# Attention sums repacked by DMAs instead of TensorE transposes, with output projection and routing moved four slots later

## The chip, the cores and the metric

The kernel runs on one core of a Trainium2 chip. The metric is the device time of one execution in microseconds, the median of three runs.

## What is computed

A gated block of a transformer on x of shape (16, 512, 256). A causal self attention and a cross attention to 64 context rows, 16 heads of 16 each, are added, projected by Wp and gated; a layer of 16 experts (15 with weights, one that passes its row on), two of which are chosen per row, and a shared part with a convolution follow. Only the first half bears on the change:

```python
y = jnp.einsum('bhqk,bhkd->bhqd', jax.nn.softmax(att, axis=-1), v)
...
y = y + jnp.einsum('bhqk,bhkd->bhqd', jax.nn.softmax(attc, axis=-1), vc)
y = y.transpose(0, 2, 1, 3).reshape(x.shape[0], T, C)
return y @ Wp + bp
```

All of it is computed in float32, with scores from three-part bf16 splits.

## The kernel before

The attention stage works on 16 batches of 512 rows, one after the other, in software pipelined bodies: "first" for batch 0, fourteen "mid" bodies, "last", and "post". A mid body does three things at once: the scores, exponentials and value products of batch b, the projections and maxima of batch b + 1, and the output projection and routing of batch b - 1. The expert stage follows behind "post".

A body has two halves, c = 0 and c = 1, of eight heads each. A half begins with four projections of the next batch; between them stand six units of row maxima. Then come 24 slots, written (c, k). Each slot issues on TensorE a score unit of half c (`score_unit`; groups g = 0 and g = 1 of twelve, names X, A, B, C), at some slots the value products of a group (`pv_cross_products`, `pv_self_products`), and whatever the tables put beside it (`besides`): units of maxima (`max_unit`) of the other half, transposes of split maxima ("mT"), value projections ("v", "vc"), output projections ("wp"), turned rows for the router ("rT"), its logits ("rl") and ranks ("rk"). `PREV_UNITS`, `CUR_UNITS`, `NEXT_UNITS` and `ROUTE_STEPS` are these tables, written by hand; every engine walks through them in the same order, so they set the order of the work on all of them.

PSUM (the accumulation memory): three banks go round for results that ScalarE takes (`claim_s`) and three for those that VectorE takes (`claim_v`). TensorE waits for the bank that was filled three units before. So it is never more than three units ahead of either engine.

Value products give unnormalised outputs in `pv_cross` ("x") and `pv_self` ("s"): 32 partitions for each of four heads, 16 of outputs and one of the row sums of the exponentials, over 512 rows. The softmax is finished thus:

- ScalarE copies each bank to `usum` (`unnormalised`, line 835).
- TensorE turns it, four transposes of 128x128 a bank (`transpose_sums`, line 1345): eight banks a batch, so 32.
- VectorE takes the reciprocal of the sums (line 1214) and multiplies (`normalise`, line 1216), into `y` or `yc`.
- GpSimd adds the cross part (`add_cross`, line 707).
- TensorE turns `y` again, eight transposes a batch (`transpose_output`, line 1463, slots (0, 1) and (0, 2) of the next body), VectorE copies to `yT` (line 1221), and `output_projection` (line 1472) multiplies by Wp in slots (0, 4) to (0, 7).

Behind the projections VectorE adds the residual (line 1227), takes the statistics (lines 1024 and 1032, "aggregate" in slot (0, 10)), GpSimd raises the variance to the power -0.5 (`route_rstd`, lines 625 and 627), VectorE normalises the rows (line 1040) and runs the routing steps.

GpSimd's order in a mid body: split of the maxima of half 0, group 1 (`split_max`, lines 675 to 682), scatters of routed rows (line 659) with the residual's bias between them (line 729), the low parts of the next batch's splits (`low_parts`, line 712), the causal masks of group 0 (`mask_group`, line 700), `route_rstd`, the split of the maxima of half 1, masks, and so on. The transpose of these maxima on TensorE (line 1326) is in slot (0, 16).

SyncE's (SP's) queue carries the split projections to DRAM and back into the stacked layout of the scores (`write_parts`, `read_stack` by pairs of heads) and the maxima (`max_rows`). ScalarE's queue carries x and the finished rows (`next_rows`, `finished_rows`).

## Time and profile before

| what | us |
|---|---|
| median of 3 runs | 1624.27 |
| lowest, highest | 1623.53, 1635.05 |
| the profiled execution | 1635.24 |
| its span, first to last instruction | 1633.5 |
| busy: TensorE, VectorE, ScalarE, GpSimd | 1498.3, 1185.4, 855.4, 888.8 |
| one middle batch of the attention stage | 71 |
| attention stage with its start and end | about 1180 |

The profiled execution is one execution with the profiler on; its own time is 1.7 us over its span, and 11 us over the median. Times in the rows below count from the start of the span. "busy" is the time in which an engine has at least one instruction at work. In a timeline a row is: start, length, engine, line of the kernel, operation, output<-inputs, and, in brackets, idle time before it and who ended it; a matmul's length runs to its modelled end, so the start of the next row tells what it costs. PE is TensorE, DVE VectorE, ACT ScalarE, POOL GpSimd.

### The profile page before, as it was taken

How to read it: one execution, taken by the hardware profiler on the slowest of the kernel's cores; microseconds unless marked ns; L12 is line 12 of the kernel's file. 1: busy time of each engine (PE TensorE's matmuls, PEld its weight loads, DVE VectorE, ACT ScalarE, POOL GpSimd, SP SyncE). 2: the span in 40 equal slices, each digit the busy share in tenths (PEclk: the TensorE clock that was granted, in tenths of full speed). 3: DMA queues.
4: the chain of work that ended last, by engine and by line, in shares of the span. 5: the costliest groups of instructions: out<-in, count | busy, mean ns of one | idle time of the engine just before them, and what ended most of it. 6: DMA issues, size and time to landing. Idle time of an engine off the chain costs nothing.

```text
span 1633.5 us, 35786 instructions
## 1 busy us (share of the span) xinstructions
PE 1498.3 (92%) x11156; PEld 952.4 (58%) x11219; DVE 1185.4 (73%) x3093; ACT 855.4 (52%) x1823; POOL 888.8 (54%) x1529
## 2 busy tenths in 40 slices
PE   4899999999999999999999999999989888888696
PEld 2456555555655555565555556555547777776574
DVE  5777787878778787877878778788445555554897
ACT  3365665666566666656656665664503233222455
POOL 2244556464655646465564656556444555655673
PEclk8999999999999999999999999999989999999898
DMA  6754544554554455545445555545635664444797
GB/s 168 190 139 122 159 150 143 160 162 146 155 154 138 140 178 149 155 145 166 149 144 175 151 149 153 150 147 184 194 129 172 216 197 146 143 141 131 235 313 232
DMA packets 190613, 268.30 MB, mean 164 GB/s; under 512 B 33048, under 2 KB 136224, under 8 KB 190432
## 3 DMA queue, kind: packets, MB, share of 16 engines
q1 hardware_dynamic: 154208, 196.35, 42.0%
q0 software_dynamic: 12960, 36.51, 6.1%
q10 hardware_dynamic: 23264, 33.19, 6.0%
q8 instruction: 94, 1.54, 0.4%
q14 instruction: 87, 0.71, 0.1%
...
## 4 chain that ended last, share of the span: by engine, by line
PE 70%; DVE 11%; ACT 7%; issue 5%; DMA 3%; POOL 3%; SPq 2%; DVEq 1%; another core or an unknown queue 0%; POOLq 0%; ACTq 0%
PE scalar_bank L1355 10%; PE pv_self L1429 9%; PE scalar_bank L1366 8%; PE vector_bank L1909 7%; PE vector_bank L1403 6%; PE vector_bank L1345 4%; PE vector_bank L1314 4%; PE vector_bank L1472 3%; DVE nmax L1199 3%; PE vector_bank L1400 3%; PE pv_cross L1412 3%; PE vector_bank L1445 2%; ACT q L808 2%; ACT parts L817 2%; PE scalar_bank L1896 2%
## 5 line engine op out<-in xcount | busy, mean ns | idle before, releaser
L1199 DVE TENSOR_REDUCE nmax<-vector_bank 128x1 f32<-128x384 f32 (+4 forms) x832 | 512.4, 641 | 88.9 <-PE vector_bank L1403 84.2
L869 ACT ACTIVATE pt<-scalar_bank 128x512 f32<-128x512 f32 x640 | 355.2, 600 | 222.0 <-PE scalar_bank L1366 217.6
L700 POOL TENSOR_SCALAR_AFFINE_SELECT pt<-pt 128x256 f32<-128x256 f32 (+1 forms) x640 | 229.8, 375 | 216.8 <-ACT pt L869 209.3
L1366 PE MATMUL scalar_bank<-stack 99*64 99x512 bf16 (+4 forms) x1280 | 283.3, 321 | 4.6 <-DMA stack<-max_scratch 2.8
L1403 PE MATMUL vector_bank<-stack 96*128 96x128 bf16 (+3 forms) x1024 | 244.6, 303 | 3.4
L1743 POOL DMA_INDIRECT rows<-pt x142 | 138.1, 972 | 128.5 <-DVE pt L1869 83.0
L1355 PE MATMUL scalar_bank<-xnT,w_qk 128*128 128x512 f32 x384 | 185.1, 607 | 1.1 <-ACT xnT L794 1.1
L1400 PE MATMUL vector_bank<-tri,ident_b 128*128 128x128 bf16 (+2 forms) x641 | 151.6, 237 | 14.8 <-DMA stack<-qk_scratch 10.9
L1429 PE MATMUL pv_self<-pt,vst 128*32 128x512 f32 (+3 forms) x2048 | 161.2, 438 | 0.1
L659 POOL DMA_INDIRECT rows<-xn,slot x128 | 131.8, 1030 | 51.6 <-issue 28.4
L1400 PEld LDWEIGHTS vector_bank<-tri,ident_b 128*128 128x128 bf16 x704 | 67.6, 97 | 151.6 <-DVE nmax L1199 77.3
L1909 PE MATMUL vector_bank<-pt 128*128 128x128 f32 x1136 | 150.1, 275 | 0.4 <-ACT pt L1757 0.4
L712 POOL TENSOR_TENSOR parts<-q,parts 128x1600 bf16<-128x1600 f32 x30 | 97.0, 3233 | 94.9 <-ACT parts L824 94.6
L1366 PEld LDWEIGHTS scalar_bank<-stack 99*128 99x128 bf16 (+1 forms) x1280 | 102.8, 101 | 62.7 <-ACT pt L869 19.8
L1909 PEld LDWEIGHTS vector_bank<-pt 128*128 128x128 f32 x1136 | 138.2, 192 | 0.7 <-ACT pt L1757 0.6
L808 ACT ACTIVATE q<-scalar_bank,bias 128x512 f32<-128x512 f32 (+1 forms) x128 | 75.4, 589 | 107.6 <-PE scalar_bank L1355 104.5
L1403 PEld LDWEIGHTS vector_bank<-stack 96*128 96x128 bf16 x1024 | 96.0, 99 | 51.0 <-issue 25.4
L1757 ACT ACTIVATE pt<-scalar_bank 128x256 f32<-128x256 f32 x142 | 54.7, 386 | 110.4 <-PE scalar_bank L1896 99.3
L1862 DVE TENSOR_TENSOR pt<-pt,vector_bank 128x128 f32<-128x128 f32 x142 | 40.2, 283 | 90.0 <-ACT pt L1764 80.0
L1429 PEld LDWEIGHTS pv_self<-pt,vst 128*32 128x32 f32 x2048 | 52.4, 109 | 83.4 <-issue 62.1
L1355 PEld LDWEIGHTS scalar_bank<-xnT,w_qk 128*128 128x128 f32 x384 | 68.9, 194 | 52.4 <-issue 50.5
L1137 DVE TENSOR_TENSOR q<-q,parts 128x512 f32<-128x512 f32 (+1 forms) x128 | 78.3, 613 | 21.5 <-ACT parts L817 17.3
...
## 6 DMA issues: line engine op xcount, KB each, us to landing
...
pt<-rows SPq DMA_DIRECT2D x16, 1024.0 KB, 6.3
...
xt<-in_x_dram ACTq DMA_DIRECT2D x15, 512.0 KB
```

The costliest lines, as they stand in the source:

```text
L659: pool.indirect_dma_start(out=rows[:, :], out_offset=bass.IndirectOffsetOnAxis(ap=slot[:, i:i + 1], axis=0), in_=src[:, i % QT, :], in_off ...
L700: pool.affine_select(out=v, in_=v, compare_op=ALU.is_ge, fill=0.0, base=0, pattern=pat, channel_multiplier=-1).then_inc(masked, 1)
L808: act.activation(q32[:, cols], bank(kind, ("proj", c, i))[:, 0:cols.stop - cols.start], ACT.Identity, bias=bias[:, 2 * i + c:2 * i + c + 1 ...
L869: act.activation(dst, bank(kind, ("st", c, k))[:, :], ACT.Exp, scale=SCALE).then_inc(scalar_drained, 1)
L1199: dve.tensor_reduce(dst, src, axis=AX, op=ALU.max, negate=True).then_inc(vector_drained, 1)
L1355: last = pe.matmul(ps[:, :], wq[("q", "cq", "k")[i]][:, k, c, :], xnT[:, k, :], start=(k == 0), stop=(k == KC - 1))
L1366: return pe.matmul(out, stack[c][0:rows, head, key0:key0 + nk], stack[c][0:rows, head, q0:q0 + nq], start=True, stop=True, **kw)
L1400: pe.matmul(ps[:, 0:n * w].rearrange("p (h t) -> p h t", t=w)[:, :, qt * P:w], ident_b[:, :], tri[:, 0:n, :], start=True, stop=False, skip ...
L1403: last = pe.matmul(ps[:, i * w:(i + 1) * w], stack[c][0:STACK, h0 + i, qt * P:(qt + 1) * P], stack[c][0:STACK, h0 + i, K0:K0 + w], start=F ...
L1429: last = pe.matmul(pv_self[32 * j:32 * j + 32, kt * P:T], vst[:, kt, c, HEAD_GROUP * g + j, :], src, start=(kt == KT_ORDER[0]), stop=(kt = ...
L1743: pool.indirect_dma_start(out=self.rows[:, :], out_offset=bass.IndirectOffsetOnAxis(ap=self.xg[r][:, self.C:self.C + 1].bitcast(U32), axis=0),
L1909: last = pe.matmul(psGU[q][:, m * P:(m + 1) * P], self.staged[q][:, c, m, :], self.xT[q][:, c, :], start=(c == 0), stop=(c == KC - 1))
```

## The change

The transposes of the sums and of the output go, and DMAs do the repacking. ScalarE copies the banks to `usum` as before. Then, twice for each half (`store_sums`), ScalarE's queue copies the rows of sums into `sums` (64 partitions of 64 numbers for a group) and the whole of `usum` for the group, 512 KB, to DRAM. VectorE inverts `sums` (128x64, `invert_sums`). SP's queue writes the inverses to DRAM (`write_inverse`), reads the outputs back as `packed` (`read_packed`: partition d times 8 plus head, cross and self side by side, 512 KB) and reads the inverses with each row repeated for 16 partitions (`read_inverse`, 512 KB). One multiplication of 128x1024 and one addition of 128x512 give half of `yT`, on GpSimd for half 0 (`first_half_outputs`, at the end of the body) and on VectorE for half 1 (`second_half_outputs`, in slot (0, 7) of the next body, `SUMS_SCALED`). `wp` is loaded in the order of `packed`, in two transfers.

The output projections go from slots (0, 4) to (0, 7) to slots (0, 10) to (0, 13), and the steps behind them follow four or five slots later. `route_rstd` keeps its place on GpSimd, between the masks of group 0 and the split of half 1's maxima, and the transpose of these keeps slot (0, 16).

```diff
-PREV_UNITS = {(0, 1): ("yT", 0), (0, 2): ("yT", 1), (0, 4): ("wp", 0), (0, 5): ("wp", 1), (0, 6): ("wp", 2), (0, 7): ("wp", 3),
-              (0, 17): ("rT", 0), (0, 18): ("rT", 1), (0, 19): ("rT", 2), (0, 20): ("rT", 3), (0, 22): ("rl",), (1, 12): ("rk",)}
...
+PREV_UNITS = {(0, 10): ("wp", 0), (0, 11): ("wp", 1), (0, 12): ("wp", 2), (0, 13): ("wp", 3),
+              (0, 22): ("rT", 0), (0, 23): ("rT", 1), (1, 0): ("rT", 2), (1, 1): ("rT", 3), (1, 2): ("rl",), (1, 16): ("rk",)}
...
+ROUTE_STEPS = {(0, 11): ("stats", 0), (0, 12): ("stats", 1), (0, 13): ("stats", 2), (0, 14): ("stats", 3), (0, 15): "aggregate",
+               (0, 19): "normalise", (1, 3): "max", (1, 4): "shift", (1, 6): "sum",
...
+ROUTE_EXP = (1, 5)
+SUMS_INVERTED = (1, 13)
+SUMS_SCALED = (0, 7)
...
+            def read_packed(s, c):
+
+                n = normalised(s, c)
+                for g in range(2):
+                    sp.wait_ge(sums_stored[c][g], 16 * (s + 1))
+                if n > 1:
+                    sp.wait_ge(y_added, YADD.credit + n - 1)
+                rows = uscr[c].rearrange("g (j r) w t -> g j r (w t)", r=32)[:, :, 0:D, :]
+                sp.dma_start(packed[:, :, :].rearrange("p w t -> p (w t)"),
+                             rows.rearrange("g j d x -> d (g j) x")).then_inc(packed_in, 16)
...
+            def write_inverse(s, c):
+
+                n = normalised(s, c)
+                sp.wait_ge(sums_inverted, n)
+                if n > 2:
+                    sp.wait_ge(inverse_in, 16 * (n - 2))
+                sp.dma_start(iscr[c].rearrange("h w (k i) -> (h w k) i", i=SUM_RUN), sums[c][:, :]).then_inc(inverse_stored, 16)
...
+            def read_inverse(s, c):
+
+                n = normalised(s, c)
+                sp.wait_ge(inverse_stored, 16 * n)
+                if n > 1:
+                    sp.wait_ge(scaled, n - 1)
+                rows = iscr[c].rearrange("h w t -> h (w t)").unsqueeze(0).to_broadcast([D, HU, 2 * T])
+                sp.dma_start(inverse[:, :, :].rearrange("p w t -> p (w t)"), rows).then_inc(inverse_in, 16)
...
+                if prev:
+                    write_inverse(b - 1, 1)
+                    read_packed(b - 1, 1)
+                    read_inverse(b - 1, 1)
                 if cur:
                     max_rows(kind, b, 0, 1)
...
                         if pair == 2:
+                            if cur:
+                                read_inverse(b, 0)
                             max_rows(kind, b, 0, 0)
                         read_stack(kind, b, 1, pair)
+                        if pair == 0 and cur:
+                            write_inverse(b, 0)
+                            read_packed(b, 0)
...
+            def first_half_outputs(kind, b):
+
+                n = normalised(b, 0)
+                pool.wait_ge(packed_in, 16 * n)
+                pool.wait_ge(inverse_in, 16 * n)
+                pool.sem_inc(passed, 1)
+                pool.tensor_tensor(packed[:, :, :], packed[:, :, :], inverse[:, :, :], ALU.mult).then_inc(scaled, 1)
+                if PARTS[kind][0]:
+                    pool.wait_ge(vector_filled, VU.upto(kind, b, ("wp", QT - 1)))
+                pool.wait_ge(scaled, n)
+                pool.sem_inc(passed, 1)
+                pool.tensor_tensor(yT[:, 0, :], packed[:, 0, :], packed[:, 1, :], ALU.add).then_inc(y_added, 1)
...
                     mask_group(kind, b, 1, 1)
+                    first_half_outputs(kind, b)
...
+            def store_sums(kind, b, c, g):
+
+                act.wait_ge(pv_drained, PV.upto(kind, b, ("s", c, g)))
+                if b > 0:
+                    act.wait_ge(inverse_stored, 16 * normalised(b - 1, c))
+                act.dma_start(sums[c][64 * g:64 * g + 64, :], usum_all[D:P:32, 2 * g:2 * g + 2, :].rearrange("j w t -> j (w t)")
+                              ).then_inc(sums_in[c], 16)
+                if b > 0:
+                    act.wait_ge(packed_in, 16 * normalised(b - 1, c))
+                act.dma_start(uscr[c, g], usum_all[:, 2 * g:2 * g + 2, :]).then_inc(sums_stored[c][g], 16)
...
                         unnormalised(kind, b, "s", c, 0)
                         if c == 1:
                             unnormalised(kind, b, "x", 1, 1)
+                            store_sums(kind, b, 1, 0)
                             unnormalised(kind, b, "s", 1, 1)
+                            store_sums(kind, b, 1, 1)
...
+            def invert_sums(s, c):
+                dve.wait_ge(sums_in[c], 32 * (s + 1))
+                dve.reciprocal(sums[c][:, :], sums[c][:, :]).then_inc(sums_inverted, 1)
+
+            def second_half_outputs(s):
+                n = normalised(s, 1)
+                dve.wait_ge(packed_in, 16 * n)
+                dve.wait_ge(inverse_in, 16 * n)
+                dve.tensor_tensor(packed[:, :, :], packed[:, :, :], inverse[:, :, :], ALU.mult).then_inc(scaled, 1)
+                dve.wait_ge(scaled, n)
+                dve.tensor_tensor(yT[:, 1, :], packed[:, 0, :], packed[:, 1, :], ALU.add).then_inc(y_added, 1)
...
             def output_projection(kind, b, t):
                 if t == 0:
-                    pe.wait_ge(vector_drained, VU.upto(kind, b, ("yT", KC - 1)))
+                    pe.wait_ge(y_added, YADD.upto(kind, b, 1))
...
-                if prev:
-                    for w in ("x", "s"):
-                        transpose_sums(kind, b, 1, 1, w)
```

The inversion of half 1 stands on VectorE behind the first subtraction of the next body, that of half 0 in slot (1, 13). Group 0 of half 0 is stored after the exponential of slot (1, 0), group 1 after that of slot (1, 9).

The first place is TensorE in slots (0, 1) to (0, 7) of the first middle body. "stack" rows into scalar_bank are scores, those into vector_bank with "tri,ident_b" maxima. Before:

```order
L1463 MATMUL vector_bank<-ident,y 128x128 x4
L1366 MATMUL scalar_bank<-stack 128x512
L1463 MATMUL vector_bank<-ident,y 128x128 x4
L1326 MATMUL vector_bank<-ident_b,mparts 96x128
L1366 MATMUL scalar_bank<-stack 128x384
L1366 MATMUL scalar_bank<-stack 128x128
L1400 MATMUL vector_bank<-tri,ident_b 128x128
L1403 MATMUL vector_bank<-stack 128x512
L1366 MATMUL scalar_bank<-stack 128x512
L1400 MATMUL vector_bank<-tri,ident_b 128x128
L1403 MATMUL vector_bank<-stack 128x512
L1472 MATMUL vector_bank<-w_p,yT 128x256 x2
```

And now, from the same score unit on:

```order
L1413 MATMUL scalar_bank<-stack 128x512
L1381 MATMUL vector_bank<-ident_b,mparts 96x128
L1413 MATMUL scalar_bank<-stack 128x384
L1413 MATMUL scalar_bank<-stack 128x128
L1447 MATMUL vector_bank<-tri,ident_b 128x128
L1450 MATMUL vector_bank<-stack 128x512
L1413 MATMUL scalar_bank<-stack 128x512
L1447 MATMUL vector_bank<-tri,ident_b 128x128
L1450 MATMUL vector_bank<-stack 128x512
L1413 MATMUL scalar_bank<-stack 128x384
L1413 MATMUL scalar_bank<-stack 128x128
L1413 MATMUL scalar_bank<-stack 128x256 x2
```

The output's transposes and the projections are gone from here; scores and maxima follow each other directly.

The second place is VectorE before the copy of half 1's turned maxima (mT), slots (0, 8) to (0, 16). Before:

```order
L1199 TENSOR_REDUCE nmax<-vector_bank 128x4
L1032 BN_AGGR mv<-stats 128x2 x4
L1199 TENSOR_REDUCE nmax<-vector_bank 128x2 x2
L1199 TENSOR_REDUCE nmax<-vector_bank 128x1 x2
L1040 TENSOR_SCALAR xn<-xr,mv,rstd 128x256 x4
L1199 TENSOR_REDUCE nmax<-vector_bank 128x1 x2
L1203 COPY mT<-vector_bank 96x128
```

And now:

```order
L1286 TENSOR_TENSOR xr<-vector_bank,xr 128x256
L1089 BN_STATS stats<-xr 128x6
L1264 TENSOR_REDUCE nmax<-vector_bank 128x1
L1089 BN_STATS stats<-xr 128x6
L1264 TENSOR_REDUCE nmax<-vector_bank 128x1
L1097 BN_AGGR mv<-stats 128x2 x4
L1264 TENSOR_REDUCE nmax<-vector_bank 128x1
L1268 COPY mT<-vector_bank 96x128
```

The aggregate (BN_AGGR) stands one maximum ahead of that copy now, where six reductions and the normalisation of the rows stood between them.

The third place is GpSimd from the end of one middle body into the next. Before:

```order
L700 AFFINE_SELECT pt<-pt 128x2x128 x2
L675 CAST mparts<-nmax 128x32
L677 TENSOR_TENSOR mres<-nmax,mparts 128x32
L680 CAST mparts<-mres 128x32
L682 TENSOR_TENSOR mparts<-mres,mparts 128x32
L633 IOTA xn 128x4
L659 DMA rows<-xn,slot 145152x264
L707 TENSOR_TENSOR y<-y,yc 128x4x64
L659 DMA rows<-xn,slot 145152x264 x2
L707 TENSOR_TENSOR y<-y,yc 128x4x64
L729 TENSOR_TENSOR xr<-xr,bpg 128x256 x4
```

And now:

```order
L744 AFFINE_SELECT pt<-pt 128x2x128 x2
L753 TENSOR_TENSOR packed<-packed,inverse 128x1024
L758 TENSOR_TENSOR yT<-packed 128x512
L719 CAST mparts<-nmax 128x32
L721 TENSOR_TENSOR mres<-nmax,mparts 128x32
L724 CAST mparts<-mres 128x32
L726 TENSOR_TENSOR mparts<-mres,mparts 128x32
L677 IOTA xn 128x4
L703 DMA rows<-xn,slot 145152x264 x3
L778 TENSOR_TENSOR xr<-xr,bpg 128x256 x4
```

Two small additions left, and the two instructions of half 0's outputs came in ahead of the split.

## Rows read from the trace of the kernel before

**Rows 1.** Windows: one middle batch; length, busy (instructions) by engine, clock, DMA share, GB/s
```profile
839.00:910.00 71.00, 69.05 (x566) 40.63 (x569) 57.02 (x155) 43.92 (x86) 41.51 (x81) 1.00 0.54 159
```

**Rows 2.** Groups by line, TensorE: busy, mean ns | idle before, releaser
```profile
L1345 PE MATMUL vector_bank<-ident,usum 128*128 128x128 f32 x512 | 79.6, 284 | 6.7 <-DVE nmax L1199 5.7 <-ACT usum L835 0.6 <-issue 0.2
...
L1463 PE MATMUL vector_bank<-ident,y 128*128 128x128 f32 x128 | 19.9, 279 | 9.7 <-DVE nmax L1199 8.8 <-POOL y L707 1.0
```

**Rows 3.** Timeline of TensorE, one middle batch
```profile
840.15 1.04 PE L1345 MATMUL vector_bank<-ident,usum 128*128 128x128 f32 x8
841.03 1.92 PE L1355 MATMUL scalar_bank<-xnT,w_qk 128*128 128x512 f32 x4
...
850.88 0.66 PE L1463 MATMUL vector_bank<-ident,y 128*128 128x128 f32 x4 [0.62 <-DVE nmax L1199]
...
852.96 1.03 PE L1472 MATMUL vector_bank<-w_p,yT 128*128 128x256 f32 x4
853.83 0.38 PE L1366 MATMUL scalar_bank<-stack 99*128 99x384 bf16 x2
...
858.32 0.39 PE L1366 MATMUL scalar_bank<-stack 99*128 99x384 bf16 x2
...
864.76 0.22 PE L1326 MATMUL vector_bank<-ident_b,mparts 128*96 128x128 bf16 x1
...
883.43 0.23 PE L1326 MATMUL vector_bank<-ident_b,mparts 128*96 128x128 bf16 x1 [0.46 <-DVE nmax L1199]
...
907.38 0.66 PE L1345 MATMUL vector_bank<-ident,usum 128*128 128x128 f32 x4
```

**Rows 4.** Timeline of ScalarE, start of the same batch
```profile
840.53 0.38 ACT L794 ACTIVATE xnT<-scalar_bank 128x256 f32<-128x256 f32 x1
...
850.01 0.58 ACT L869 ACTIVATE ct<-scalar_bank 128x512 f32<-128x512 f32 x1
...
851.63 1.75 ACT L869 ACTIVATE pt<-scalar_bank 128x512 f32<-128x512 f32 x3
```

**Rows 5.** Timeline of VectorE, the same batch
```profile
844.62 1.19 DVE L1137 TENSOR_TENSOR q<-q,parts 128x512 f32<-128x512 f32 x1
...
846.87 0.68 DVE L1137 TENSOR_TENSOR q<-q,parts 128x512 f32<-128x512 f32 x1
...
850.13 0.23 DVE L1137 TENSOR_TENSOR q<-q,parts 128x64 f32<-128x64 f32 x1 [0.32 <-ACT parts L817]
...
860.40 0.37 DVE L1032 BATCH_NORM_AGGREGATE mv<-stats 128x2 f32<-128x6 f32 x4
...
886.77 0.50 DVE L1069 TENSOR_TENSOR prob<-prob,z 128x64 f32<-128x64 f32 x1
```

**Rows 6.** Timeline of GpSimd, the same batch
```profile
851.97 3.23 POOL L712 TENSOR_TENSOR parts<-q,parts 128x1600 bf16<-128x1600 f32 x1
...
863.33 0.31 POOL L682 TENSOR_TENSOR mparts<-mres,mparts 128x32 bf16<-128x32 f32 x1
...
883.95 3.23 POOL L712 TENSOR_TENSOR parts<-q,parts 128x1600 bf16<-128x1600 f32 x1 [4.77 <-ACT parts L824]
```

**Rows 7.** Durations of like operations: by source line (min/median/max ns), and groups by line
```profile
L2184 DVE TENSOR_TENSOR yT<-yT,pt x2: 1215/1220/1225, 1530.0 to 1531.2; 128x1024 f32<-128x1024 f32 x2
...
L2138 POOL TENSOR_TENSOR stack<-stack,pt 128x1024 f32<-128x1024 f32 x4 | 10.3, 2565 | 21.0 <-ACT pt L2077 20.8
...
L1214 DVE RECIPROCAL recip_s<-vector_bank 128x16 f32<-128x16 f32 x64 | 16.3, 255 | 54.5 <-PE vector_bank L1345 37.8 <-issue 16.6
```

**Rows 8.** DMA issues: count, KB each, median us to landing
```profile
x<-xr ACTq DMA_DIRECT2D x15, 512.0 KB, 3.7
```

**Rows 9.** Timeline and DMA issues, end of the attention stage
```profile
1174.69 1.85 PE L1345 MATMUL vector_bank<-ident,usum 128*128 128x128 f32 x12
...
1180.29 3.69 PE L1472 MATMUL vector_bank<-w_p,yT 128*128 128x256 f32 x16 [0.99 <-issue]
...
stack<-L_ffn_expert_down_w_dram SPq DMA_DIRECT2D x1, 1024.0 KB, 8.6
```

147 lines of the change are left out of this document (51 added, 96 removed).

## The prediction

> **What bounds the kernel now.** I read three views in this order. The first is the busy time of each engine over one batch of the attention stage [rows 1]. In its 71.0 us TensorE is busy 69.05 us, VectorE 57.0, ScalarE 43.9 and GpSimd 41.5. So TensorE's stream of instructions is the bound, VectorE follows at 80%, and a batch gets shorter only if TensorE issues less and doesn't wait instead. Second come the groups by line [rows 2]: what the change takes from TensorE. Third are the timelines of the four engines in one batch [rows 3 to 6]: who is how far ahead of whom. Below, t is the time since the end of the last value product of the batch before: the transposes behind it start at 907.38, so the same place one period earlier is 836.4.
>
> **What goes from TensorE.** 32 transposes of the sums (512 in all) and 8 of the output (128) leave every batch [rows 2]. By busy time they are 79.6/16 + 19.9/16 = 6.2 us; by the clock eight in a row take 840.15 to 841.03, 0.11 each, so 40 are 4.4 us. I take 5.3, the middle. With them goes TensorE's own idle time before them, (6.7 + 9.7)/16 = 1.0 us, nearly all for banks that VectorE hadn't drained; one is the 0.62 at 850.88 [rows 3]. The 0.46 at 883.43 goes too, since the work around it moves. Together 6.8 us a batch: if nothing came in their place, 15 to 16 batches would give some 100 us.
>
> **What comes in their place, step by step.** (a) The start of a batch. Eight transposes cover the last copies of the turned input on ScalarE: the last one ends at 840.91 [rows 4], and the first projection starts at 841.03 [rows 3], 0.88 after the inputs were turned. Without the cover TensorE waits those 0.88 less what little it had spare: 0.8 us. The two transfers that ScalarE now issues before these copies cost it little, since one full-size transfer is issued while activations go on.
>
> (b) The first slots of half 0. The exponentials start at 850.01 behind the splitting of the projections [rows 4], and follow at 0.5 us each. A slot of TensorE without an output projection takes 0.45, and TensorE may be three score banks ahead. Today four projections of 0.87 (852.96 to 853.83) stand in slots 4 to 7 and fill that time; the change puts them into slots 10 to 13. Slot 10 begins at t = 21.9 now (858.32) [rows 3]. Less all that is removed or moved before it (0.5, 0.9, 1.2, 0.6 and 3.4) plus (a) it could begin at 16.1. But exponentials begin at t = 13.6 less 0.5 = 13.1, and the bank of slot 10 is free after nine more of them and two parts: 17.8. Wait: 1.7.
>
> (c) VectorE in slot 7. The product of 128x1024 is 1.22 us [rows 7] and the sum of 128x512 about 0.7, if the port is free. VectorE reaches its slots' first maximum after the subtraction at 850.13 (t = 13.7, then 13.2) [rows 5]. Seven reductions and copies, these two and the next one make the first bank free at 19.6, and the output projection wants it at 18.3. Wait: 1.3, of which 0.3 comes back since projections now fill small gaps in slots 10 to 13.
>
> (d) The statistics of the routing. They follow the projections: "aggregate" stands in slot (0, 15) instead of (0, 10). On GpSimd the power stands ahead of the split of the maxima of half 1, and TensorE turns these in slot (0, 16), as before. Today the aggregate runs at 860.40 [rows 5], power and split are done by 863.64 [rows 6], 2.9 after the aggregate's end; TensorE comes at 864.76 [rows 3]. After the change the aggregate ends some 1.5 after TensorE leaves slot 15 and the split 2.9 later, while slot 16 gives TensorE 2.1 us of work. Wait: 2.3, the largest single one, and it is on TensorE in every batch that has a batch before it.
>
> (e) The router. Turned rows 2 and 3 and the logits move into the first slots of half 1, where VectorE still subtracts; the logits come one slot after the last turned row instead of two. I sum 1.3 us of waiting there, and 0.4 at the end of half 0.
>
> (f) The rest of half 1. The reciprocals of 128x64 are new. 16 columns take 0.25 us [rows 7], so 64 take between that and four times as much: 0.6 us. With routing steps four slots later VectorE is 93% busy there: 0.4. The last value product waits for the copy that the transposes hid: 0.3.
>
> Sum: 0.8 + 1.7 + 1.0 + 2.3 + 1.7 + 0.7 = 8.2 given back for 6.8 freed: +1.4 us a batch.
>
> (g) The port of VectorE and GpSimd. A VectorE product of two inputs in SBUF is held up while GpSimd runs one: the subtraction at 844.62 takes 1.19, its like at 846.87 0.68; the product of only 64 columns at 886.77 takes 0.50, and ends just after GpSimd's 3.23 us instruction of 883.95 [rows 5, 6]. The products of slot 7 run at t = 17 to 19. GpSimd's own one of 3.23 starts at t = 15.6 today (851.97, right behind its scatters) [rows 6]. It now has first the outputs of half 0 (2.6 and 1.3 us by its own rate [rows 7], less the two adds of 0.7 that go), so I work it out at 17.3, give or take 1. Bounds: 0 if it starts behind the second product, 2.7 if it slips between the two. I take 0.6, by the nearest row (a loss of 0.5). The Trainium skill says in its page "SBUF — State Buffer", "Who interferes with whom", that such a product and a GpSimd instruction that reads SBUF exclude each other for the whole instruction. The trace agrees at 886.77; by that rule the whole upper bound is due if they meet, which is the third rival.
>
> **Transfers.** Each batch adds two writes and one read of 512 KB per half, a broadcast read of 512 KB, and the small ones: about 4.2 MB on 11.3 (159 GB/s by 71 us). A transfer of 512 KB lands in 3.7 us [rows 8]. For half 1 I get: inverted at t = 9, written 11, read back 16, wanted at 17. That hides, with 1 us to spare. For half 0 they land at the end of the masks. SP's queue waits for an inversion between the stack's pairs 0 and 1 of half 1, which are wanted only in the next batch. GpSimd's late split parts make the stacks of half 0 land at t = 36.5, wanted at 37.3. I count 0, at worst 1 us.
>
> **Edges.** The first batch has transposes and no routing: -2. The fourteen middle ones: +1.4 + 0.6 = +2.0 each, +28. The last one 0. Behind it nothing hides the new path: today the projections start 5.6 us after the last value product (1174.69 to 1180.29) [rows 9]. Now it is copy, small transfer, inversion, write, broadcast read, two products: 0.9 + 2 + 0.7 + 2 + 3.7 + 2 = 11.3 less what TensorE saves, so at least +3; with the experts' weights ahead in SP's queue (8.6 us for 1 MB [rows 9]) up to +12. I take +6.
>
> Sum: -2 + 28 + 0 + 6 = +32 us. The profiled execution took 1635.24 (span 1633.5), so the like of it would take 1667. It lies 11 us above the median of 1624.27; on the median I forecast 1656.
>
> **The rivals.** First: the freed time mostly stays (faster). If VectorE and ScalarE keep up better than I think, so that only (a) and (d) stand, a batch gets 6.8 - 3.1 = 3.7 shorter: -52 over fourteen, -2 + 6 at the edges, so 1576. For it: TensorE is the bound and waits only 1.5 us of a batch for others now. Against: the exponentials' pace of 0.5 and the moved projections are in the rows.
>
> Second: (a) to (d) stand and (e) and (f) vanish, since VectorE catches up during (d): +5.8 - 6.8 = -1.0 a batch, -14 + 4 = 1614, no change that can be told. For it: VectorE is idle 14 of 71 us.
>
> Third: full exclusion at the port, +1.4 + 2.7 = +4.1 a batch: 57 + 4, so 1685. For it: GpSimd's start at 17.3 lies inside the window. It decides if that instruction starts between t = 15 and 18.3. Against: one late transfer for half 0 moves it out.
>
> **How the numbers follow.** A measurement of this kernel can tell 1% (16 us) from no change. My forecast 0.50 (1656; its own range 1636 to 1682), first rival 0.20, second 0.18, third 0.12. Faster by over 1% (under 1608) takes the first rival and a little of the second: 0.22. Within 1% (to 1640) takes most of the second and the lower edge of the forecast: 0.26. Slower 0.52. The range 1598 to 1690 cuts off most of the first rival and the outer part of the third.
>
> **What would show it.** Right: a period of 73 us in the windows; TensorE's busy time near 64 of it; a wait of some 2 us before the transpose of the maxima, released by GpSimd; waits of the output projection for VectorE's sum; waits of the first projection for the copies. Wrong: a period under 70, or the maxima's transpose without a wait (my order of aggregate, power and split would not bind). If the product in slot 7 takes over 2 us, the third rival is at work; if stacks or the inverses are what is waited for, it is the transfers, which I count as hidden.

## The result and the profile after

The changed kernel takes 1781.37 us (median of ten runs, 1774.35 to 1788.48) beside 1625.11 us of the kernel before: a ratio of 1.096, 95% interval 1.0927 to 1.0993. It is slower, and by some 156 us instead of the forecast 32. The forecast 1656 and its whole range miss it.

The page of the profiled execution (1790.05 us), its busy times and the granted clock in 40 slices:

```profile
span 1788.3 us, 34467 instructions
PE 1524.2 (85%) x10516; PEld 924.7 (52%) x10579; DVE 1145.8 (64%) x2869; ACT 852.3 (48%) x1823; POOL 908.2 (51%) x1497
PEclk8998989899898988999899989989877999999898
```

The last row is the one to see. A 9 stands for 0.90 and more, and the kernel before has it in nearly all of its slices; here every second slice or so is at 8 tenths, through the attention stage, which is the left three quarters of the row. One middle batch of the kernel before had 1.00 [rows 1]. Below it are two neighbouring batches of the changed kernel, then three short stretches within the first of them (length, busy and instructions of TensorE, its weight loads, VectorE, ScalarE, GpSimd; granted clock, DMA share, GB/s):

```profile
929.34:1007.96 78.62, 69.88 (x523) 38.28 (x528) 54.21 (x141) 43.82 (x87) 43.02 (x79) 0.93 0.68 193
1007.96:1089.93 81.97, 72.51 (x524) 39.65 (x528) 54.94 (x141) 43.67 (x87) 41.35 (x78) 0.90 0.62 181
...
947.70:951.00 3.30, 3.27 (x11) 2.48 (x12) 1.63 (x4) 0.60 (x1) 3.27 (x2) 0.51 0.21 76
961.00:964.50 3.50, 3.50 (x22) 1.79 (x24) 2.27 (x5) 2.41 (x5) 1.74 (x6) 0.52 0.97 286
981.00:986.00 5.00, 5.00 (x33) 1.77 (x33) 1.07 (x4) 2.01 (x4) 1.74 (x4) 0.66 0.29 99
```

TensorE issues 40 transposes less in a batch and is nevertheless busy 69.9 to 72.5 us of it, where it was 69.05 [rows 1]. In each of the three stretches it has work all the time and does it at, or near, the lower of its two levels (1.2 instead of 2.4 GHz). Such a stretch of 3.3 us at 0.51 holds what 1.7 us hold at full clock.

What comes ahead of each stretch is in TensorE's timeline of the same batch, with the rows in between left out. A bracket is the idle time ahead of the row, and what ended it:

```profile
930.53 1.98 PE L1402 MATMUL scalar_bank<-xnT,w_qk 128*128 128x512 f32 x4 [0.64 <-ACT xnT L842]
939.44 0.39 PE L1413 MATMUL scalar_bank<-stack 99*128 99x512 bf16 x1 [0.38 <-ACT q L856]
940.22 0.39 PE L1413 MATMUL scalar_bank<-stack 99*128 99x384 bf16 x2 [0.33 <-ACT ct L928]
941.19 0.23 PE L1447 MATMUL vector_bank<-tri,ident_b 128*128 128x128 bf16 x1 [0.58 <-DVE nmax L1264]
947.73 2.04 PE L1510 MATMUL vector_bank<-w_p,yT 128*128 128x256 f32 x4 [2.60 <-DVE nmax L1264]
950.63 1.17 PE L1510 MATMUL vector_bank<-w_p,yT 128*128 128x256 f32 x4
956.64 1.71 PE L1476 MATMUL pv_self<-pt,vst 128*32 128x512 f32 x16
960.87 0.23 PE L1381 MATMUL vector_bank<-ident_b,mparts 128*96 128x128 bf16 x1 [2.19 <-issue]
961.25 0.63 PE L1450 MATMUL vector_bank<-stack 96*128 96x512 bf16 x1
965.18 0.38 PE L1450 MATMUL vector_bank<-stack 96*128 96x512 bf16 x1
967.49 0.44 PE L1487 MATMUL vector_bank<-ident,xn 128*128 128x128 f32 x2 [0.27 <-DVE nmax L1264]
977.91 0.44 PE L1487 MATMUL vector_bank<-ident,xn 128*128 128x128 f32 x2 [0.64 <-DVE nmax L1264]
979.26 1.93 PE L1492 MATMUL vector_bank<-router_w,xT 128*128 128x16 f32 x16 [0.42 <-DVE xT L1113]
981.42 3.07 PE L1476 MATMUL pv_self<-pt,vst 128*32 128x512 f32 x16
```

The brackets are the steps (a) to (e) of the prediction, nearly all in place and size; the wait of (c) varies, from 2.15 to 4.61 over 13 batches (mean 3.1). The pairs of like work show the clock: the first output projection takes 2.04 and the next 1.17; a product of 96x512 takes 0.63 at 961.25 and 0.38 at 965.18; 16 value products take 3.07 behind the logits where such a group took 1.71 at 956.64, in an undisturbed stretch. What stands ahead of the three stretches is a wait of 2.60, a wait of 2.19, and 1.06 us of waits followed by the narrow products of the router.

On VectorE and GpSimd, the product and sum of slot 7 and the chain of step (d):

```profile
945.03 1.23 DVE L1278 TENSOR_TENSOR packed<-packed,inverse 128x1024 f32<-128x1024 f32 x1 [1.29 <-DMA inverse<-inverse_scratch]
946.29 0.69 DVE L1280 TENSOR_TENSOR yT<-packed 128x512 f32<-128x512 f32 x1
...
948.41 3.23 POOL L763 TENSOR_TENSOR parts<-q,parts 128x1600 bf16<-128x1600 f32 x1
958.16 0.23 POOL L669 TENSOR_SCALAR rstd<-mv 128x4 f32<-128x4 f32 x1 [3.38 <-DVE mv L1097]
958.48 1.05 POOL L671 TENSOR_TENSOR rstd<-rstd,half 128x4 f32<-128x4 f32 x1
960.52 0.24 POOL L726 TENSOR_TENSOR mparts<-mres,mparts 128x32 bf16<-128x32 f32 x1
```

VectorE waited for the inverses; GpSimd's long instruction began only behind both products, so they took 1.23 and 0.69, as if alone. The transfers of that path, from SyncE's timeline and the table of DMA issues (KB, median us to landing):

```profile
936.47 0.36 SPq L493 DMA_DIRECT2D inverse_scratch<-sums  x1
939.96 0.52 SPq L502 DMA_DIRECT2D inverse<-inverse_scratch  x1
...
inverse<-inverse_scratch SPq DMA_DIRECT2D x32, 512.0 KB, 5.4
```

The 32 KB of inverses took 3.5 us from the issue of their write to the issue of the read that waits for it (936.47 to 939.96; 2.3 to 5.3 in other middle batches), and the broadcast read 5.4.

Behind the last batch, TensorE's last value products (they end at 1314.46) and its output projection:

```profile
1312.10 2.36 PE L1476 MATMUL pv_self<-pt,vst 128*32 128x512 f32 x32 [0.56 <-ACT usum L883]
...
1337.52 6.63 PE L1510 MATMUL vector_bank<-w_p,yT 128*128 128x256 f32 x16 [14.84 <-DVE yT L1280]
```

The output projection starts 23.1 us behind the last value product instead of 5.6, and takes 6.63 instead of 3.69 [rows 9].

In all the tables below the period is measured from the start of one batch's turning of its inputs to the next, as a mean of the 13 such intervals between the 3rd and the 16th, all in the attention stage. The tail is what follows the 16th: the last middle batch, the last batch, the router behind it and the experts.

| kernel | period, us | TensorE busy | clock | tail, us |
|---|---|---|---|---|
| before | 71.28 | 69.31 | 1.00 | 580.8 |
| changed | 80.42 | 71.29 | 0.91 | 619.0 |

So of the 154.8 us between the two spans, 13 x 9.14 = 118.8 lie in these intervals and 38.2 in the tail; the front is 2.3 shorter. The last value product of all comes 23.2 us later after the 16th start than it did (two batches, 11.6 each); the path behind it is 17.5 longer and the output projection 2.9; all that follows it took 5.4 less. In that last part, whose code is nearly the same in every kernel here, the executions profiled for this document took between 436 and 450 us, so a tail is known to some 10 us only.

### The profile page after: what moved, and what is told of

Its sections match the earlier page's. It is cut to its first block and busy times, and to the rows that moved or that the text cites. A ratio compares the mean times of both kernels' runs of the same rounds, so it can differ in the third digit from the quotient of the medians.

```text
span 1788.3 us, 34467 instructions
## 1 busy us (share of the span) xinstructions
PE 1524.2 (85%) x10516; PEld 924.7 (52%) x10579; DVE 1145.8 (64%) x2869; ACT 852.3 (48%) x1823; POOL 908.2 (51%) x1497
## 5 line engine op out<-in xcount | busy, mean ns | idle before, releaser
L928 ACT ACTIVATE pt<-scalar_bank 128x512 f32<-128x512 f32 x640 | 350.3, 605 | 370.8 <-PE scalar_bank L1413 367.1
L1413 PE MATMUL scalar_bank<-stack 99*64 99x512 bf16 (+4 forms) x1280 | 305.5, 344 | 15.8 <-ACT ct L928 5.2
L1450 PE MATMUL vector_bank<-stack 96*128 96x128 bf16 (+3 forms) x1024 | 260.0, 317 | 7.2 <-issue 3.8
L1768 POOL DMA_INDIRECT rows<-pt x142 | 138.4, 975 | 125.8 <-DVE pt L1894 80.4
L1402 PE MATMUL scalar_bank<-xnT,w_qk 128*128 128x512 f32 x384 | 183.1, 601 | 10.1 <-ACT xnT L842 10.1
L1476 PE MATMUL pv_self<-pt,vst 128*32 128x512 f32 (+3 forms) x2048 | 187.1, 495 | 4.1 <-ACT usum L883 4.1
L1447 PE MATMUL vector_bank<-tri,ident_b 128*128 128x128 bf16 (+2 forms) x641 | 156.8, 245 | 20.0 <-DMA stack<-qk_scratch 10.7
L703 POOL DMA_INDIRECT rows<-xn,slot x128 | 141.1, 1103 | 59.9 <-issue 31.4
L1413 PEld LDWEIGHTS scalar_bank<-stack 99*128 99x128 bf16 (+1 forms) x1280 | 108.1, 107 | 110.9 <-issue 47.1
L1510 PE MATMUL vector_bank<-w_p,yT 128*128 128x256 f32 x256 | 93.5, 505 | 64.2 <-DVE nmax L1264 49.3
L856 ACT ACTIVATE q<-scalar_bank,bias 128x512 f32<-128x512 f32 (+1 forms) x128 | 75.4, 589 | 100.1 <-PE scalar_bank L1402 92.0
L1476 PEld LDWEIGHTS pv_self<-pt,vst 128*32 128x32 f32 x2048 | 57.5, 119 | 101.5 <-issue 71.9
L1510 PEld LDWEIGHTS vector_bank<-w_p,yT 128*128 128x128 f32 x256 | 60.6, 258 | 76.2 <-DVE yT L1280 67.1
```

Of the source, the lines that this page charges most:

```text
L703: pool.indirect_dma_start(out=rows[:, :], out_offset=bass.IndirectOffsetOnAxis(ap=slot[:, i:i + 1], axis=0), in_=src[:, i % QT, :], in_off ...
L928: act.activation(dst, bank(kind, ("st", c, k))[:, :], ACT.Exp, scale=SCALE).then_inc(scalar_drained, 1)
L1402: last = pe.matmul(ps[:, :], wq[("q", "cq", "k")[i]][:, k, c, :], xnT[:, k, :], start=(k == 0), stop=(k == KC - 1))
L1413: return pe.matmul(out, stack[c][0:rows, head, key0:key0 + nk], stack[c][0:rows, head, q0:q0 + nq], start=True, stop=True, **kw)
L1447: pe.matmul(ps[:, 0:n * w].rearrange("p (h t) -> p h t", t=w)[:, :, qt * P:w], ident_b[:, :], tri[:, 0:n, :], start=True, stop=False, skip ...
L1450: last = pe.matmul(ps[:, i * w:(i + 1) * w], stack[c][0:STACK, h0 + i, qt * P:(qt + 1) * P], stack[c][0:STACK, h0 + i, K0:K0 + w], start=F ...
```

## The experiments

Two theories. The first: each place where TensorE stands idle or does thin work costs itself and, behind it, a stretch at the lower clock. The rival: the waits cost only themselves, and the matmuls are slow for the sake of the added transfers, or the repacking loses in some other way. Results in the order of the argument; ratios are to the kernel before, with their 95% intervals.

| kernel | median, us | ratio (interval) | profiled, us | period | TensorE busy | clock | tail |
|---|---|---|---|---|---|---|---|
| f3 late order alone | 1746.72 | 1.0764 (1.0735, 1.0793) | 1752.96 | 79.33 | 73.09 | 0.95 | 593.1 |
| g1 one wait in the kernel before | 1662.46 | 1.0250 (1.0225, 1.0275) | 1661.73 | 73.95 | 70.28 | 0.98 | 572.9 |
| g2 the same wait, filled | 1652.31 | 1.0179 (1.0161, 1.0196) | 1652.05 | 73.24 | 71.52 | 1.00 | 572.5 |
| g3 24 narrow products | 1737.21 | 1.0706 (1.0684, 1.0728) | 1736.15 | 79.40 | 77.69 | 0.95 | 576.5 |
| h3 8 narrow products | 1653.53 | 1.0197 (1.0168, 1.0225) | 1653.83 | 73.43 | 71.59 | 0.99 | 572.0 |
| f1 changed, waits filled | 1745.65 | 1.0713 (1.0647, 1.0778) | 1761.37 | 78.27 | 70.84 | 0.98 | 616.1 |
| f2 changed, power behind | 1737.07 | 1.0700 (1.0674, 1.0726) | 1740.78 | 76.87 | 68.42 | 0.94 | 615.6 |
| f4 changed, order relaid | 1725.78 | 1.0643 (1.0604, 1.0682) | 1728.13 | 75.84 | 67.05 | 0.97 | 614.7 |
| g4 mended | 1692.45 | 1.0412 (1.0383, 1.0442) | 1704.01 | 74.79 | 67.95 | 0.96 | 605.1 |
| h1 mended and filled | 1680.56 | 1.0345 (1.0315, 1.0376) | 1685.39 | 73.33 | 68.71 | 0.99 | 605.5 |
| h2 mended, no inverse read | 1662.97 | 1.0251 (1.0225, 1.0277) | 1662.01 | 71.98 | 65.81 | 0.99 | 600.8 |
| k1 late order, mended, transposes kept | 1683.32 | 1.0332 (1.0298, 1.0366) | 1683.64 | 74.68 | 71.12 | 0.97 | 587.5 |

Period, busy time, clock and tail are those of one profiled execution, which was above the median by 10.1 us in the kernel before, 8.7 in the changed one, 15.7 in f1 and 11.6 in g4, and by 6.3 or less in the others. So medians decide where they and the periods differ. Period less busy time is TensorE's idle time in a batch: 1.97 in the kernel before, 9.13 in the changed one. Where two kernels give TensorE the same work, a difference of busy time is the clock's.

**The late order alone (f3).** Transposes kept, tables as in the changed kernel:

```diff
-PREV_UNITS = {(0, 1): ("yT", 0), (0, 2): ("yT", 1), (0, 4): ("wp", 0), (0, 5): ("wp", 1), (0, 6): ("wp", 2), (0, 7): ("wp", 3),
...
+PREV_UNITS = {(0, 7): ("yT", 0), (0, 8): ("yT", 1), (0, 10): ("wp", 0), (0, 11): ("wp", 1), (0, 12): ("wp", 2), (0, 13): ("wp", 3),
...
```

> The kernel before, transposes kept, with the late order alone: transposes of the output in slots 7 and 8, output projection in 10 to 13, statistics, aggregate and router where the changed kernel has them. Theory (the late order brings the waits of steps (d) and (e) and the clock's fall by itself): 2.3 + 1.7 of waits and up to 3.4 of clock a batch, so 1625 rises to 1690 to 1740. Rival (the repacking by DMA is at fault, its transfers or the products of slot 7): 1640 or less.

1746.72: over the top of the theory's 1740 and far from the rival's 1640. No sums are repacked here, and 8.05 of the 9.14 us by which the period grew are there. Its waits are those of steps (b), (d) and (e), and its clock falls behind the wait of (d) (0.53 from 870.0 to 873.6, the wait ends at 869.49). Three of its 13 intervals have a clock of 1.00 throughout, with the same waits as the others (that of (d) is 2.19 in all three); they last 76.4 to 76.7. So the order's waits cost some 5.3 us and the clock another 2.8 on average.

**One wait in the kernel before (g1), and the same wait filled (g2).**

```diff
+                if kind == "mid":
...
+                    for w in (1024, 384):
+                        flat = bv[:, :, :, :].rearrange("p c t d -> p (c t d)")
+                        pool.tensor_tensor(late_sum[:, 0:w], flat[:, 0:w], flat[:, 0:w], ALU.add).then_inc(late, 1)
...
                 if cur:
                     split_max(kind, b, 1, 0)
```

g2 has besides, on TensorE in slot 16 ahead of the wait:

```diff
+            FILLERS = {(0, 16): (17, 9)}
...
+                    for _ in range(n):
+                        pe.matmul(ps[:, :], ident_b[:, :], tri[:, :, :].rearrange("p a k -> p (a k)"), start=True, stop=True)
```

> The kernel before with one wait put in, nothing else: in the 14 middle batches GpSimd adds 128x1024 and 128x384 elements that nobody reads (some 3.4 us by the rate of its product of 128x1024, 2.36) ahead of the split of the maxima of half 1, so that TensorE stands idle some 2.3 us before the transpose of the maxima in slot 16, as in the changed kernel. Theory (a wait costs itself and a stretch at half clock behind it): 2.3 + 1.7 = 4.0 a batch, +56, 1681. Rival (a wait costs only itself): +32, 1657, the clock stays at 1.00. A third way (there is slack behind it, the wait is made good): under 1645.

> The same with nine products of 128x128 by 128x512 bf16 (unread, 1.9 us) on TensorE in that wait. Theory: the wait ends when it did, the clock stays at 1.00: +32, 1657, some 24 us faster than its twin with the idle wait. Rival: both alike within 0.5%, or this one slower.

The wait became 1.91 us. These are rows of g1's timeline and windows behind it:

```profile
742.95 0.23 PE L1334 MATMUL vector_bank<-ident_b,mparts 128*96 128x128 bf16 x1 [1.91 <-issue]
743.29 0.38 PE L1411 MATMUL vector_bank<-stack 96*128 96x512 bf16 x1
744.25 0.63 PE L1411 MATMUL vector_bank<-stack 96*128 96x512 bf16 x1
747.93 0.38 PE L1411 MATMUL vector_bank<-stack 96*128 96x512 bf16 x1
...
743.90:745.50 1.60, 1.60 (x8) 1.00 (x6) 1.41 (x3) 1.22 (x3) 0.76 (x2) 0.50 0.75 175
```

The same product of 96x512 takes 0.38, then 0.63, then 0.38 again: the clock goes down nearly a microsecond after TensorE has resumed and comes back some 3 us later. In g2, with nine unread products in that wait, it stays up:

```profile
735.40:743.40 8.00, 8.00 (x74) 4.04 (x66) 6.81 (x15) 3.03 (x6) 4.67 (x13) 1.00 0.54 154
```

g2 is 10 us (0.6%) faster than g1, with intervals that don't meet. Nothing but the unread products differs, so the fall of the clock is a cost of its own. The size was less than half of what I expected (10, not 24): in four of g1's 13 intervals the clock didn't fall (72.9 to 73.0 us as in g2), in eight others it cost 1.1 to 1.6 and in one 3.1. Nor is the clock at 1.00 everywhere without the wait: in two of the 13 intervals of the kernel before it is 0.98, and they last 72.7 instead of 71.0; g2 has two such as well (74.6 instead of 72.9).

**Narrow work in the kernel before (g3, h3).** Unread fp32 products with 16 columns in slot 16, 24 or 8 of them:

```diff
+            FILLERS = {(0, 16): (17, 24)}
...
+                    for _ in range(n):
+                        pe.matmul(ps[:, 0:16], ident[:, :], ident[:, 0:16], start=True, stop=True)
```

> The kernel before with 24 narrow fp32 products of 128x128 by 128x16 (unread) in slot 16 of half 0 of the 14 middle batches; 16 such, the logits, take 1.93 us, so 24 take some 2.8. TensorE isn't idle here, its array is only little used. Theory with narrow work counting like a wait: 2.8 + 1.7 = 4.5 a batch, +63, 1687, and a stretch at half clock behind them. Rival (only idle time lowers the clock): +39, 1663, the clock at 1.00.

> The kernel before with 8 instead of 24 narrow fp32 products of 128x128 by 128x16 in slot 16 (16 instructions, as many as the logits, which take 1.93 us). Theory 1 (so little narrow work between full work keeps the clock, as the logits in the kernel before do): +1.9 a batch of 14, 1649, the clock at 1.00. Theory 2 (any narrow work of this length lowers it): 1.7 to 5 us more a batch, 1673 to 1720.

My size for g3 was wrong at the start: the logits' 16 instructions are 8 products, so 24 products are 48 instructions and 5.8 us at that rate, not 2.8. The period grew by 8.1. The windows of g3:

```profile
784.54 7.77 PE L1486 MATMUL scalar_bank<-ident 128*128 128x16 f32 x48
...
785.70:788.00 2.30, 2.30 (x21) 2.30 (x20) 0.00 (x0) 0.00 (x0) 0.00 (x0) 0.89 0.97 247
788.00:791.00 3.00, 3.00 (x16) 3.00 (x15) 0.00 (x0) 0.00 (x0) 0.00 (x0) 0.50 0.47 106
791.00:797.80 6.80, 6.80 (x41) 4.91 (x44) 3.75 (x8) 2.61 (x5) 1.10 (x3) 0.51 0.15 38
```

The trace shows no idle time of TensorE here, and yet the clock is at 0.50 to 0.51 for 10 us; g3 ends 50 us above the theory's 1687. A queue without gaps doesn't keep the clock. Eight such products (1.9 us) add 2.15 to the period: six of the 13 intervals last 72.8 us (1.8 above the 71.0 of before, the clock at 1.00), six 74.1 to 74.4 (clock 0.98). Two of 13 have 0.98 in the kernel before too, so work like the logits, put a second time between wide work, adds some four. At 1653.53 h3 lies near the 1649 of the first theory and far below the second's range. In the changed kernel 1.06 us of waits stand ahead of the logits, and the clock fell during or just behind them in both batches that I followed.

**The waits of the changed kernel filled (f1).** 22 wide unread products a batch, in slots 10 and 16 and beside the router:

> The changed kernel with 22 extra products of 128x128 by 128x512 bf16 a batch, which nobody reads, put ahead of three waits of TensorE: 10 ahead of the first output projection, 8 ahead of the transpose of the maxima of half 1 (slot 16), 2 and 2 ahead of the last turned row and the logits. The waits still end when they did; only TensorE isn't idle in them. Theory (clock): behind each of these places the granted clock is at half for 3 to 5 us in the changed kernel (0.51, 0.52, 0.66 in the windows), and it falls because TensorE stood idle or did narrow work. Then the clock stays at 1.00 behind the first two places, and a batch gets 3.3 to 7 us shorter: 1781 falls to 1680 to 1730. Rival (the matmuls are slow there for another reason, such as the added transfers, or the waits alone cost): no gain, 1781 or up to 15 more, and the stretches stay at half.

1745.65, 36 less than the changed kernel: theory in kind, below its size (51 to 101 less). The four executions lie far apart (1726.12 to 1761.37), and the trace is that of the longest. The windows of two batches show why the gain is small, and below them what VectorE and GpSimd did in the second:

```profile
832.02:907.41 75.39, 69.78 (x544) 38.51 (x549) 54.34 (x141) 43.58 (x87) 42.97 (x79) 1.00 0.72 204
982.34:1064.71 82.37, 71.73 (x545) 39.78 (x550) 57.54 (x141) 43.52 (x87) 43.21 (x78) 0.96 0.65 180
...
1000.60 3.21 POOL L763 TENSOR_TENSOR parts<-q,parts 128x1600 bf16<-128x1600 f32 x1
1000.84 4.30 DVE L1278 TENSOR_TENSOR packed<-packed,inverse 128x1024 f32<-128x1024 f32 x1 [4.11 <-DMA inverse<-inverse_scratch]
...
1006.70 1.62 PE L1510 MATMUL vector_bank<-w_p,yT 128*128 128x256 f32 x3 [6.16 <-DVE nmax L1264]
```

Five of the 13 intervals have the clock at 1.00 throughout and last 74.7 to 75.4, mean 75.1. That is the changed kernel's batch with its waits but without its low clock. In three others the third rival came true: GpSimd's instruction and VectorE's product start within 0.24 us of each other (here GpSimd's first), and the product takes 4.30 instead of 1.23 (4.52 and 4.58 in the other two). The Trainium skill, "SBUF — State Buffer", "Who interferes with whom", says that such a pair excludes each other for the whole instruction; these rows agree: the product ends 1.33 behind GpSimd's 3.21, about its own length.

**The power behind the split of the maxima (f2).**

```diff
-                if prev:
+                if prev and not cur:
                     route_rstd(b)
...
                 if cur:
                     split_max(kind, b, 1, 0)
+                    if prev:
+                        route_rstd(b)
                     mask_group(kind, b, 0, 1)
```

> The changed kernel with GpSimd's power (the inverse root for the routing) behind the split of the maxima of half 1 instead of ahead of it. It takes away the wait of 2.19 us before the transpose of the maxima. Theory (each wait costs itself and a stretch at half clock): 2.2 + 1.7 = 3.9 us a batch, 15 batches: 1781 falls to about 1722, and the clock stays at 1.00 in slots 16 to 20. Rival 1 (the wait alone): 2.2 a batch, 1748. Rival 2 (what is freed is waited for at the next place): 1770 or more.

1737.07, 44 us less: between the theory's 1722 and the first rival's 1748, a little nearer the rival. The table tells more. TensorE's idle time a batch fell by only 0.7 (9.13 to 8.45), though the wait of 2.19 is gone: the wait ahead of the first output projection is 3.8 to 4.9 us now in ten of 13 batches. So most of the wait came back at the next place, as the second rival has it. TensorE's busy time fell by 2.9 (71.29 to 68.42) for the same instructions: what f2 gains is the clock.

**Projection two slots later, power behind, logits three slots behind the last turned row (f4).**

> The changed kernel with its three waits taken out by order alone: VectorE's product two slots later (slot 9), the output projection in slots 12 to 15, the power behind the split of the maxima, the logits three slots behind the last turned row instead of one. Theory: waits (c), (d) and most of (e) go with their stretches at half clock, (a), (b) and (f) stay (about 3.6): 71.0 - 6.8 + 3.6 = 67.8 a batch, 1781 falls to 1580 to 1640 (the tail behind the last batch keeps what it lost, some 20). Rival (transfers or the port are at fault): above 1700.

1725.78, above the rival's 1700. The old waits are gone, and a new one stands in their place, on the maxima's own path. The first row is TensorE in f4, the next two are SyncE in f4, the last two SyncE in the kernel before:

```profile
827.84 0.62 PE L1415 MATMUL scalar_bank<-stack 99*64 99x512 bf16 x4 [3.88 <-DMA stack<-max_scratch]
...
820.23 0.58 SPq L471 DMA_DIRECT2D max_scratch<-mT  x1
824.68 0.76 SPq L473 DMA_DIRECT2D stack<-max_scratch  x1
...
852.77 0.32 SPq L469 DMA_DIRECT2D max_scratch<-mT  x1
854.20 0.70 SPq L471 DMA_DIRECT2D stack<-max_scratch  x1
```

Slots 4 to 11 are without projections now, so TensorE is at slot 12 early, before the maxima have gone to memory and back. But this way has become longer as well. TensorE turned these maxima at 817.95 in f4 and at 851.57 in the kernel before, so their read left 6.7 us after the turning instead of 2.6. In f4 the write stands behind the new read of the inverses in SyncE's queue and takes 4.5 us to the issue of the next read instead of 1.4. It is 3.0 us or more in all 13 batches of f4 and of the changed kernel, and about 1.4 in most of the kernel before, of f3 and of k1; without the read of half 1's inverses (h2, below) it is 1.4 to 2.3 in 11 of 13. The 4.1 us lost there are about the wait of 3.88. So the rival has part of the truth: the added transfers are at fault for this wait, while the order exposes it.

**The mended kernel (g4),** power behind, inverses sooner, router further into half 1:

```diff
+                    if prev and c == 0:
+                        invert_sums(b - 1, 1)
...
-                        if prev and (c, i) == (0, 0):
-                            invert_sums(b - 1, 1)
...
+                        if pair == 3 and cur:
+                            write_inverse(b, 1)
+                            read_packed(b, 1)
```

> The changed kernel with three edits: the power behind the split of the maxima; the inversion of half 1 ahead of VectorE's first maxima and its write ahead of the last pair's stack reads, so that the inverses land some 2.5 us sooner; the last two turned rows two slots later, the logits in slot 5 of half 1, the router's steps three slots later. Theory (each wait costs itself and a stretch): waits of 2.2, 1.3 and 1.0 go with 3 to 5 us of half clock, so 7.5 to 9.5 a batch of the changed kernel's 80.4: 71 to 73 a batch, 1640 to 1675. Rival (waits alone cost): 1781 - 15 x 4.5 = 1713.

1692.45: 89 less than the changed kernel, beyond the rival's 68, short of the theory's 106 to 141. Of the 5.6 us a batch by the periods, 2.3 are idle time and 3.3 TensorE's busy time, which is the clock. The wait of (d) is gone, those beside the router fell from 1.06 to 0.61, and there is no stretch behind the logits any more. But the inverses came no sooner: their write left at t = 7.0 instead of 10.1, the read back was issued at 13.1 and landed at 19.8 (18.7 in the changed kernel). The wait there is longer than it was:

```profile
741.94 2.05 PE L1516 MATMUL vector_bank<-w_p,yT 128*128 128x256 f32 x4 [3.19 <-DVE nmax L1270]
...
741.94:747.00 5.06, 5.06 (x17) 3.33 (x19) 2.37 (x5) 0.60 (x1) 5.03 (x6) 0.52 0.20 69
...
inverse<-inverse_scratch SPq DMA_DIRECT2D x32, 512.0 KB, 6.4
```

**That wait filled (h1), and without the read of the inverses (h2).**

> The mended kernel (1692) with products nobody reads in the one long wait that it has left: 13 of 128x128 by 128x512 bf16 ahead of the first output projection (it waits 3.19 us there and runs the next 5.06 us at a granted clock of 0.52), and 60 such behind the last batch, where TensorE waits some 15 us for the sums. Theory (the clock's fall is a cost of its own): the clock stays at 1.00 behind the wait, 5.06 x 0.48 = 2.4 us less a batch, 36 in all, and 3 more in the tail, where 16 instructions of the output projection took 6.6 instead of 3.7: 1653. Rival (the wait is all of it): 1690 or more.

> The mended kernel without the read of the inverses of half 1: VectorE's product in slot 7 multiplies the sums by themselves instead, so this kernel leaves the normalisation of half 1 out. The product waits for nothing that is late: VectorE starts it 2.4 us sooner. Theory 1 (the late inverse makes the wait before the output projection, and the wait the fall of the clock): the wait of 3.19 falls to 0.8 and 2.4 us of half clock go with it, 4.8 a batch, 1692 falls to 1620. Rival 1 (only the wait goes): 1656. Rival 2 (the wait is made by the banks that VectorE can't drain while it multiplies, whenever it does): it stays over 2 us, 1675 or more.

h1: 12 us less, a third of the 39 expected, and nearer the rival. The clock is at 1.00 throughout in eight of the 13 intervals, where g4 had none, and the period is 1.46 shorter (2.4 expected). Behind the last batch 60 products filled the wait and the output projection took 3.72 instead of 6.60, but the tail didn't shrink (605.5 and 605.1).

h2: 29 less than g4, near the first rival's 36; theory 1's 72 is far. The wait before the output projection fell from 3.19 to 1.22 in ten of the 13 batches, rather than to 0.8. The period fell by 2.81, and the table splits this: 0.67 of idle time and 2.14 of TensorE's busy time, for the same instructions. So the clock gave back nearly the 2.4 expected, while most of the wait came back elsewhere, ahead of units of maxima (up to 2.5 us in a batch). One interval at full clock:

```profile
700.54:771.68 71.14, 65.36 (x527) 36.36 (x527) 53.89 (x141) 43.23 (x87) 41.85 (x79) 1.00 0.72 208
```

The late inverses are thus worth 2 us a batch by the medians and 2.8 by the periods, and even with them at no cost at all the kernel is 2.5% slower than before.

**Late order, mended, transposes kept (k1).**

> The late order with the transposes kept (1747), with two of the three edits of the mended kernel: the power behind the split of the maxima, and turned rows, logits and router's steps later. It and the mended kernel (1692) now differ in the repacking alone. Theory (the repacking costs more than its 40 transposes free, because VectorE's product and the late inverses stop the output projection): this kernel's wait of 2.19 goes, and the 0.6 and 0.4 at the router, with 2 to 3 us of half clock: 79.3 - 5.5 = 73.8 a batch or less, tail 590, so 1640 to 1675, faster than 1692. Rival (the repacking itself pays, only the late order loses): slower than 1692.

1683.32 against g4's 1692.45: faster by 0.8% by the two ratios, but outside the expected 1640 to 1675. The periods are alike (74.68 and 74.79); the difference of the spans, 20 us, is nearly all tail (587.5 and 605.1). Up to the end of the last output projection k1 is 28 us shorter in this tail, and 10 longer behind it, where the code is nearly the same. In a batch the repacking neither wins nor loses much once both are mended; g4's profiled execution was 11.6 us above its median and k1's 0.3, so up to 0.8 us a batch can be hidden in this comparison.

k1 also shows the clock's price most plainly. Its TensorE idles 3.5 to 3.6 us in each of the 13 intervals, and they last 72.7 to 72.8 with the clock at 1.00 (two), 74.4 to 74.5 at 0.98 (six), and 75.7 at 0.95 (five). So the clock costs 1.9 us of the mean of 74.7. It falls in two places where the kernel before kept it, one of them behind three waits that sum to only 1.02 (0.38, 0.33 and 0.31). Two intervals and that place:

```profile
196.36:269.12 72.76, 69.18 (x564) 40.65 (x568) 57.34 (x155) 43.53 (x87) 41.36 (x81) 1.00 0.50 151
417.94:493.67 75.73, 72.19 (x563) 42.53 (x568) 57.48 (x155) 43.75 (x87) 41.16 (x81) 0.95 0.49 144
...
730.30:734.30 4.00, 3.91 (x23) 2.38 (x23) 2.31 (x4) 3.12 (x7) 3.97 (x4) 0.62 0.15 48
```

## Why the prediction was wrong, point by point

**Right: what is waited for.** Measured in the batch from 926.37: (a) 0.64 for 0.8; (b) 0.38 + 0.33 + 0.58 = 1.3 for 1.7; (d) 2.19 for 2.3, released as said by GpSimd behind aggregate and power; (e) 0.27 + 0.64 + 0.42 = 1.3 for 1.7; (f) some 0.2 for 0.7. (c) was 2.60 for 1.0. Their sum is 8.3 for 8.2, if partly by compensation. TensorE's idle time says the same over 13 batches: 9.13 instead of 1.97, so 7.2 more, where 8.2 less the 1.0 that the transposes had waited makes 7.2.

**Wrong in size: what was freed.** With the clock at 1.00 TensorE is busy 69.0 us a batch in the kernel before and 65.2 to 65.6 in h2, which issues what the changed kernel issues. So the 40 transposes had cost it some 3.6 us, not the 5.3 that I took as the middle of 6.2 and 4.4, and "6.8 freed" was 1.7 too high. By waits and freed work alone a batch grows by 7.2 - 3.6 = 3.6.

**Wrong in size: the inverses.** Step (c) had them "read back 16" at t, one microsecond ahead of need. They landed at 18.7: the write waits in SyncE's queue behind the stack's reads (t = 10.1) and takes 3.5 instead of 2, and the broadcast read takes 5.4 where I took 3.7 from a plain load of as many bytes [rows 8]. So "I count 0" for the transfers was wrong, and they are (c)'s missing 1.6: with the inverses not waited for (h2) the wait is 1.22, near the forecast 1.0.

**The step that failed: "Sum: ... +1.4 us a batch".** It has no term for TensorE's clock. I saw 1.00 in [rows 1] and took it as given; it went with a stream with almost no holes. With the waits alone a batch lasts 75.1 (f1's intervals at 1.00, with the fillers in them); the kernel had 80.4. So of the 9.1 us, 3.8 are waits less what was freed, where I forecast 2.0, and 5.3 are the clock. TensorE's busy time gives nearly the same: 71.3 in the changed kernel against 65.4 for the same work at 1.00, so 5.9, of which 0.3 was there before. The forecast sign "busy time near 64" was thus right for the work and wrong for the clock. That the clock is a cost of its own is shown by g2 against g1 (same wait, clock up or down), by f1, and by the intervals of f3 and k1, which differ in the clock alone; that the late order's waits call it forth, by f2, f3 and g4.

**The port (g).** In the changed kernel 0, not 0.6: GpSimd's instruction starts at t = 22.0, not 17.3: GpSimd had waited 4.18 us ahead of the product of half 0 and 3.07 for its own scatters (1.54 in the kernel before). "One late transfer for half 0 moves it out" was the reason given against the third rival, and it held in part; the scatters weren't in it. f1 shows that the price was right: 3.1 us when they meet.

**The edges.** First batch -2.3 for -2. Last batch some +14 for 0: it has the late order too, and I gave it no waits. Behind it +17.5 for +6: the inverses' write stands behind five weight loads in SyncE's queue (1322.46), the packed sums of half 1 wait for GpSimd's outputs of half 0 (read at 1328.31), and then read, product and sum follow. I had allowed +12 with the weights in it, not the second.

Together: 14 middle batches, waits 14 x (3.8 - 2.0) = 25, clock 14 x 5.3 = 74, last batch 14, post 11.5: 125 on top of the forecast's 32 is 157, beside 155 between the spans. (The output projection behind the last batch, 2.9 longer at the lower clock, and the 5.4 shorter rest aren't in this sum.)

**The rivals.** None had 1781. The second (VectorE catches up, 1614) and the first (1576) fail on (c) to (e). The rival that I didn't write is the one that decided: TensorE's own rate.

**Left open.** From batch to batch of the changed kernel the wait of (c) goes from 2.15 to 4.61 us and the clock from 0.94 to 0.90. The batches of 81.6 to 82.0 us all have 0.90, but their waits are anything from 2.55 to 3.79, so the wait doesn't tell the two kinds apart; which small shift does wasn't tried. Nor was why k1 falls behind three waits of 1.0 in sum while others of that size pass.
